# Local attention in another order with its normalisations on ScalarE, and causal attention's projection in twelve pieces between its steps

### What does this kernel compute?

```python
def _layernorm(x, axis=-1, eps=1e-05):
    m = jnp.mean(x, axis=axis, keepdims=True)
    v = jnp.var(x, axis=axis, keepdims=True)
    return (x - m) / jnp.sqrt(v + eps)
...
    # local attention: key 0, and keys within 2 of the query; query 0 sees all keys
    q = (x @ wq.T + bq).reshape(B, S, H, D).transpose(0, 2, 1, 3)
    k = (x @ wk.T + bk).reshape(B, S, H, D).transpose(0, 2, 1, 3)
    v = (x @ wv.T + bv).reshape(B, S, H, D).transpose(0, 2, 1, 3)
    scores = jnp.where(attn_mask[None, None], scores, NEG)
    scores = scores + pos_bias[None, None]
    scores = jnp.where(scores < GATING_THRESHOLD, NEG, scores)
    probs = jax.nn.softmax(scores, axis=-1)
    ctx = jnp.einsum('bhij,bhjd->bhid', probs, v)
...
    # causal attention
    scores = jnp.einsum('bhqd,bhkd->bhqk', q, k) / jnp.sqrt(jnp.float32(HD))
    scores = scores - (m * rel)[None]
    scores = jnp.where(causal_mask[None, None], scores, -jnp.inf)
    attn = jax.nn.softmax(scores, axis=-1)
    out = jnp.einsum('bhqk,bhkd->bhqd', attn, v)
```

### Which lines change?

In local attention the two normalisations that DVE computed as (x - mean) * rstd are computed by ACT as rstd * x + shift, with shift = -mean * rstd from a small DVE instruction; the output's goes into a tile of its own and no longer over y. The loop over batches is written out. The last six query and key tiles of the next batch's projection go between the spreads of the probabilities; the scores of query 0 follow the spreads, and the first group's scores come before the second output projection. The products with keys are issued earlier on DVE. In causal attention the stretch that projected batches 1 to 3 is gone: its four turns and eight products are pieces 0 to 11, one in each step of quad 0 and the first three of quad 1, in the ring of the maxima between the second and the third head. The output of the last block has a tile of its own, and its normalisation is done in quad 2.

The constants, and the local block on PE and ACT:

```diff
+        EARLY = 2
+        TILE_AFTER = {3: 2, 6: 3, 9: 4, 13: 5, 16: 6, 19: 7}
...
+        def batches(front, with_keys, first_scores, rest, outputs):
 
 
             front(0)
             with_keys(0)
-            rest(0, True)
-            with eng.Fori(1, B - 1) as b:
-                rest(b, True)
-            rest(B - 1, False)
+            first_scores(0)
+            for b in range(B):
+                rest(b, b < B - 1)
             outputs(B - 1)
...
+                            if more and i in TILE_AFTER:
+                                project_inputs(b + 1, [TILE_AFTER[i]])
...
                         pe.wait_ge(s_mixed_lo, 2 * b + g + 1)
-                        if more and g == 0:
-                            pe.wait_ge(s_qkv_out, QKV * (b + 1) + QK + 2)
+                        if g == 0:
+                            pe.wait_ge(s_mult, 2 * PRODS * (b + 1))
+                        elif more:
+                            pe.wait_ge(s_g_biased, b + 2)
...
-                    scores(0)
-                    pe.wait_ge(s_y, 2 * b)
+                    scores(b, 1)
                     query0_probs()
-                    scores_by_token(0)
+                    scores_by_token(b, 1)
                     query0_mix()
-                    scores(1)
                     query0_turn()
                     if more:
                         turn_tokens(b + 1, 0)
-                    scores_by_token(1)
                     query0_values()
                     if more:
                         turn_tokens(b + 1, 1)
                     query0_ends()
                     probs_by_feature(0)
                     if more:
-                        project_inputs(b + 1, range(QK))
-                        pe.wait_ge(s_qkv_out, QKV * (b + 1) + QK)
+                        project_inputs(b + 1, range(EARLY))
                     probs_by_feature(1)
                     spread_probs(0)
                     spread_probs(1)
                     if more:
+                        with_keys(b + 1)
                         project_inputs(b + 1, range(QK, QKV))
                     project(0)
+                    if more:
+                        first_scores(b + 1)
                     project(1)
-                    if more:
-                        with_keys(b + 1)
-
-                batches(pe, front, with_keys, rest, lambda b: None)
...
+
+                def tokens_normed(b, g):
+                    act.wait_ge(s_shift, b + 1)
+                    act.wait_ge(s_g_mix, b)
+                    for t in range(GT * g, GT * (g + 1)):
+                        act.activation(xn[:, t, :], x[:, BT * b + t, :], ACT.Identity, bias=shift[:, t:t + 1],
+                                       scale=rstd[:, t:t + 1]).then_inc(s_xn, 1)
...
-                    act.activation(g_exp[:], g_score[:], ACT.Exp, bias=g_small[:, 0:1]).then_inc(s_g_exp, 1)
-                    scores_out(0)
+                    scores_out(b, 1)
                     act.wait_ge(s_g_pt, b + 1)
                     act.activation(g_prob_t[:], banks[:, g_bank[0], 0:BT * 2 * H], ACT.Copy).then_inc(s_g_pt_out, 1)
+                    exponent(0)
                     if more:
                         deviation0(b + 1)
                     act.wait_ge(s_g_mix, b + 1)
                     act.activation(g_mix[:], banks[0:2 * H, g_bank[1], 0:E], ACT.Copy).then_inc(s_g_mix_out, 1)
-                    exponent(0)
-                    scores_out(1)
+                    if more:
+                        tokens_normed(b + 1, 0)
                     act.wait_ge(s_g_mt, b + 1)
                     act.activation(gm_hi[:], banks[:, g_bank[0], 0:KT * 2 * H], ACT.Copy).then_inc(s_g_mt_hi, 1)
+                    high_parts(0)
                     if more:
+                        tokens_normed(b + 1, 1)
                         high_tokens(b + 1, 0)
-                    high_parts(0)
+                    exponent(1)
                     if more:
                         high_tokens(b + 1, 1)
                     act.wait_ge(s_ends_t, b + 1)
                     act.wait_ge(s_spread, 2 * SPREADS * b)
                     act.activation(ends_hi[0:96], banks[0:96, g_bank[0], 0:KT * P], ACT.Copy).then_inc(s_ends_hi, 1)
-                    exponent(1)
+                    if b:
+                        output_deviations(b - 1)
                     probs_out(0)
                     high_parts(1)
+                    if b:
+                        outputs_normed(b - 1, 0)
                     if more:
-                        inputs_out(b + 1, range(QK // 2))
-                    if not is_first(b):
-                        output_deviations(b - 1)
-                    if more:
-                        inputs_out(b + 1, range(QK // 2, QK))
+                        inputs_out(b + 1, range(EARLY))
+                    ends_out(0)
                     probs_out(1)
-                    ends_out(0)
-                    ends_out(1)
+                    if b:
+                        outputs_normed(b - 1, 1)
+                    for i in range(2 * SPREADS):
+                        if i == SPREADS + KT - 1:
+                            ends_out(1)
+                        if more and i in TILE_AFTER:
+                            inputs_out(b + 1, [TILE_AFTER[i]])
                     mixed_high(0)
                     if more:
                         inputs_out(b + 1, range(QK, QKV))
+                        with_keys(b + 1)
+                    outputs_out(0)
                     mixed_high(1)
-                    outputs_out(0)
+                    if more:
+                        first_scores(b + 1)
                     outputs_out(1)
 
                 def output_deviations(b):
                     act.wait_ge(s_var2, GT * 2 * (b + 1))
                     act.activation(std2[:], moments2[:, :, :, 1], ACT.Sqrt, bias=EPS).then_inc(s_std2, 1)
 
-                batches(act, front, lambda b: None, rest, output_deviations)
+                def outputs_normed(b, g):
+                    act.wait_ge(s_shift2, b + 1)
+                    for t in range(GT):
+                        act.activation(z[:, g, t, :], y[:, g, t, :], ACT.Identity, bias=shift2[:, g, t:t + 1],
+                                       scale=rstd2[:, g, t:t + 1]).then_inc(s_yn, 1)
```

DVE of the local block:

```diff
                     dve.wait_ge(s_rstd, b + 1)
-                    dve.wait_ge(s_g_mix, b)
-                    for t in range(BT):
-                        dve.tensor_scalar(xn[:, t, :], x[:, bass.ds(BT * b + t, 1), :].rearrange("p a n -> p (a n)"),
-                                          moments[:, t, 0:1], rstd[:, t:t + 1], ALU.subtract, ALU.mult)\
-                           .then_inc(s_xn, 1)
+                    dve.scalar_tensor_tensor(shift[:], moments[:, :, 0], -1.0, rstd[:], ALU.mult, ALU.mult)\
+                       .then_inc(s_shift, 1)
...
+                    gate(0)
                     if more:
                         token_stats(b + 1)
-                    gate(0)
+                    normalise(0)
                     if more:
-                        tokens_normed(b + 1)
-                    normalise(0)
+                        inverse(b + 1)
+                    gate(1)
...
+                    low_parts(0)
+                    if b:
+                        output_moments(b - 1)
                     if more:
                         low_tokens(b + 1, 0)
-                    low_parts(0)
...
-                    gate(1)
+                    normalise(1)
                     if more:
                         low_tokens(b + 1, 1)
-                    normalise(1)
...
-                    if not is_first(b):
-                        outputs_normed(b - 1)
+                    if b:
+                        output_inverse(b - 1)
                     multiply_values(0)
+                    if more:
+                        heads(b + 1)
                     add_last_offset(dve, b, 0)
+                    dve.wait_ge(s_x, 2 * b)
                     multiply_values(1)
 
                     dve.wait_ge(s_added[0], len(SUMS) * (b + 1))
                     dve.tensor_copy(mixed[:, 0, :, 0:1], ctx0[:]).then_inc(s_mixed0, 1)
                     add_last_offset(dve, b, 1)
+                    if more:
+                        global_scores(b + 1)
                     low_mixed(0)
+                    if more:
+                        multiply_keys(b + 1, 0)
                     add_offsets(dve, b, 1)
                     low_mixed(1)
                     if more:
-                        with_keys(b + 1)
-
-                def outputs_normed(b):
+                        multiply_keys(b + 1, 1)
```

The causal block: where the pieces stand, then PE's piece and ACT's share of it (DVE takes the low part after it in the same way):

```diff
-        y = part_hi[:].bitcast(F32).rearrange("p a n -> p (a n)").rearrange("p (t e) -> p t e", e=E)
+        y = sb("d_y", [P, BT, E])
...
-        def schedule(eng, project_qk, project_v, attend, finish, settle):
-
+        TURNS, PRODUCTS = 4, 8
+
+        def slot_of(unit, project, n):
+
+            if project is None:
```

(180 more changed lines are left out.)

240 lines of the change are left out of this document (129 added, 111 removed).

### Where does the old version spend its time?

How to read it: one execution, slowest core, us unless ns; L and a number is a source line. 1 busy time by engine, 2 the same in 40 slices (tenths; PEclk the granted TensorE clock), 3 DMA queues, 4 the chain that set the end, 5 groups by cost and what they waited for, 6 DMA issues and landing times. The chain is left out here.

```text
span 1730.4 us, 25529 instructions
## 1 busy us (share of the span) xinstructions
PE 1387.4 (80%) x8729; PEld 952.4 (55%) x8729; DVE 1140.1 (66%) x2445; ACT 770.8 (45%) x1317; POOL 513.3 (30%) x571
## 2 busy tenths in 40 slices
PE   2888888765888899956788888888888887558997
PEld 1464545444687788955445454445443542346776
DVE  4677878683344576643976877786778681366886
ACT  2333333222454333312045665665566567455552
POOL 1332515133411455530011212221221223124664
PEclk7888888867999899977578998998999999778999
DMA  4000000006962000019405520542252200010001
GB/s 145 0 1 1 1 0 0 0 1 124 180 133 50 1 1 0 1 48 178 77 2 135 72 41 28 129 56 37 83 91 39 39 2 2 11 40 1 25 25 49
DMA packets 80655, 80.03 MB, mean 46 GB/s; under 512 B 51376, under 2 KB 66528, under 8 KB 77472
## 3 DMA queue, kind: packets, MB, share of 16 engines
q1 hardware_dynamic: 61504, 69.27, 19.3%
q10 hardware_dynamic: 17856, 8.65, 2.6%
q0 software_dynamic: 1184, 0.70, 0.6%
HBM read 56.43 MB, written 20.97 MB: 45 GB/s over the span
## 5 line engine op out<-in xcount | busy, mean ns | idle before, releaser
L1893 ACT ACTIVATE d_prob<-banks 128x512 f32<-128x512 f32 x576 | 313.2, 598 | 235.3 <-PE banks L1707 228.3
L2013 DVE TENSOR_REDUCE d_top<-banks 128x1 f32<-128x512 f32 (+3 forms) x512 | 275.4, 583 | 94.2 <-PE banks L1740 77.0
L2108 POOL TENSOR_SCALAR_AFFINE_SELECT d_prob<-d_prob 128x256 f32<-128x256 f32 (+1 forms) x320 | 115.5, 361 | 553.9 <-ACT d_prob L1893 546.0
L1707 PE MATMUL banks<-d_queries,d_keys 54*128 54x512 f32 (+3 forms) x768 | 151.3, 432 | 51.7 <-ACT d_prob L1893 44.7
L1726 PE MATMUL banks<-d_keys,d_queries 52*128 52x512 f32 (+3 forms) x768 | 154.0, 440 | 41.1 <-DVE d_top_rows L1989 10.3
L1756 PE MATMUL banks<-d_prob,d_value 128*17 128x512 f32 (+3 forms) x1536 | 168.0, 530 | 15.6 <-POOL d_prob L2108 13.2
L1707 PEld LDWEIGHTS banks<-d_queries,d_keys 54*128 54x128 f32 x768 | 68.9, 197 | 193.1 <-ACT d_prob L1893 152.9
L2013 DVE TENSOR_REDUCE d_top_late<-banks 128x1 f32<-128x256 f32 (+3 forms) x256 | 112.2, 481 | 15.8 <-PE banks L1740 15.8
L1726 PEld LDWEIGHTS banks<-d_keys,d_queries 52*128 52x128 f32 x768 | 74.1, 211 | 84.5 <-DVE d_top L2013 32.0
L1281 POOL TENSOR_TENSOR b_h_lo<-b_act_ring,b_h_hi 128x512 fp32r<-128x512 f32 x64 | 84.3, 1326 | 87.3 <-DVE b_h_hi L1264 87.3
L2440 POOL TENSOR_TENSOR f_square<-f_relu 128x512 f32<-128x512 f32 x64 | 85.4, 1359 | 78.6 <-ACT f_relu L2319 78.3
(11 more groups left out here) (356 smaller groups left out, 3502.4 us busy)
## 6 DMA issues: line engine op xcount, KB each, us to landing
d_keys<-d_scratch SPq DMA_DIRECT2D x93, 128.0 KB, 6.5
d_queries<-d_scratch SPq DMA_DIRECT2D x93, 128.0 KB, 8.2
d_scratch<-d_part_hi SPq DMA_DIRECT2D x32, 256.0 KB, 2.1
d_scratch<-d_part_lo SPq DMA_DIRECT2D x32, 256.0 KB, 2.1
c_raw_b<-in_L_ffn_fc_B_dram SPq DMA_DIRECT2D x20, 256.0 KB, 5.9
c_raw_a<-in_L_ffn_fc_A_dram SPq DMA_DIRECT2D x20, 256.0 KB, 3.6
x<-in_L_attn_x_dram SPq DMA_DIRECT2D x4, 1024.0 KB, 9.7
out_dram<-x SPq DMA_DIRECT2D x8, 512.0 KB, 2.9
```

Of the source, the lines that this page charges most:

```text
L1707: last = pe.matmul(banks[:, S_BANK + (first + slot) % BANKS, off:off + G - at], keys[rows, quad, p, kt * P:(kt + 1) * P], queries[rows, qu ...
L1893: act.activation(prob[:, n % PROBS, h, :], banks[:, S_BANK + i % BANKS, :], ACT.Exp)\
L2013: dve.tensor_reduce(out, banks[:, MAX_BANK + (HEADS * n + h) % max_ring(unit), off * P:(off + width) * P], AX_X, ALU.max, negate=True)\
L2108: pool.affine_select(out=tri, in_=tri, pattern=pattern, compare_op=ALU.is_ge, fill=0.0, base=0, channel_multiplier=-1).then_inc(s_causal, 1)
```

### How long did it take before?

| | us |
|---|---|
| median of 3 runs | 1747.2 |
| lowest, highest | 1733.53, 1747.96 |
| the profiled execution's own time | 1732.18 |
| its span | 1730.4 |

### What was predicted before the run?

The prediction took DVE to set local attention's batches, with PE the next limit, and a projection stretch to hold up causal attention: 40 + 19 - 3 = 56 us off about 1746 gave 1690 us, range 1668 to 1722.

### Did it help?

The kernel now needs 1.4% less time.

The changed kernel takes 1711.87 us (median of 4 runs, 1705.59 to 1723.48) against 1744.2 us before (4 runs, 1733.53 to 1747.96): a ratio of 0.9855 with a 95% interval of 0.9815 to 0.9896. By the medians that is 32 us less, by the ratio about 25, and the two profiled executions differ by 26.6. Executions of one kernel differ by up to 1.4%, with the granted clock (the changed kernel: 1705.59 us at 0.893, 1723.48 us at 0.874), so small differences are read in the traces, and of the kernel with local attention alone changed the profiled execution was a slow one (1721.61 us, median 1702.62), from which only the length of a turn is read.

A forecast was written before the change was run, and what follows sets the result against it.

The forecast's parts named there:

- 16 in causal attention: Causal attention: 19 us saved by replacing the projection stretch with pieces, less 3 us given back for batch 1's statistics.
- Local attention, 12 us a turn and 40 us in all: Local attention: 12 us saved in each of three turns of 85.25 us, plus 4 for the last batch.
- The 4 us put down for the last batch: Local attention's last batch: 4 us saved, beside 12 us for each of three turns.
- What would bring it: Local attention: DVE sets a batch; normalisations moved to ACT take off 2.67 and 4.79 us, closed waits another 4 to 7.
- the tiles between the spreads only as a risk: Local attention: projection tiles set between spreads can make the value products wait for PE; no size given.
- Causal attention, 17.5 us of stretch against 11 us of pieces, 6.5 saved in each of three batches: Causal attention: pieces fill steps' idle time, eight products still cost most of 1.38 us each; 19 us saved in all.
- That DVE would wait for ACT behind the fifth tile: Causal attention: a fifth tile in a three-bank ring makes DVE wait for ACT; no size given.
- Statistics of batch 1 beside the first maxima, 3 us given back: Causal attention: batch 1's statistics, now beside maxima alone, cost 3 us of the gain.
- The strongest way to the other side: Causal attention: low PE clock, held banks, 36 us a batch, costing 55; local gains 40: about 1762 us; slower-by-over-1% chance 0.04.

### Why was the prediction right or wrong?

The prediction was 1690 us, in a range of 1668 to 1722, from 40 us gained in local attention and 16 in causal attention. Measured were 1711.87 us, 32 less than before by the medians and about 25 by the ratio. The time lies in the range and the direction is right, but the gain is about half of the 56 us that were forecast. **The main cause of the measured outcome:** local attention gained 38 us in the trace, as its new order lets PE project the next batch between the spreads that DVE consumes (with six projection tiles put back ahead of the spreads, a turn of 72.6 us took 81.2, and the kernel 1736.61 us, as long as before). Causal attention gave back 14 us in the trace: its twelve pieces cost about what the removed stretch had cost, the output's normalisation was moved to a place where it costs more, the stretch with batch 1's statistics in it grew by 5 us, and the last batch took 4 us more at a lower granted clock of PE. With local attention changed alone the kernel took 1702.62 us, 9 less than with both changes; the intervals of these two overlap, so that causal attention lost rests on the traces: from its first to its last exponential 620.5 us in the one of the kernel before, and 628.9, 631.1 and 631.9 in the three that hold the changed causal block.

- **Local attention, 12 us a turn and 40 us in all: the size was right.** A turn, from one gating of query 0's scores to the next, went from 85.0 to 72.6 us, and to the start of causal attention 38.2 us were saved. The 4 us put down for the last batch did not come: from its gating of query 0's scores to causal attention it took 436.1 us before and 434.7 after, the second block with it.
- **What would bring it: wrong, so the right size was luck in part.** The step held that DVE sets the turn and that the 7.5 us of normalisation taken off it were most of the gain. With them back on DVE in the new order the turn was 74.6 us, only 2.0 longer, though DVE did 6.5 us more, and the kernel took 1715.27 us. With the six tiles put ahead of the spreads the turn was 81.2 us, 8.6 longer, and the kernel 1736.61 us, a ratio of 0.9984 to the kernel before. There DVE waited 14.94 us for PE ahead of the value products; in the kernel before it had waited 1.88 us in that place, after 4.79 us of normalisation. Taking the work off DVE without moving the tiles had turned it into a wait. The 3.8 us by which that turn was still shorter than 85.0 belong to the normalisations and the rest of the order together; they are not separated. DVE was busy 70 us of 85, but its work and PE's stood one behind the other; a busy share of 83% was read as a bound of its own. The prediction saw the tiles between the spreads only as a risk. PE's granted clock in a turn also rose, from 0.82 to 0.91, and its matmuls took 61.5 us instead of 71.3; how much of the gain is owed to that is not separated, as one turn of the same local code took 77.4 us at 0.84.
- **Causal attention, 17.5 us of stretch against 11 us of pieces, 6.5 saved in each of three batches: this term failed.** In the third batch the gap before quad 1 fell by 15.35 us; the pieces lengthened quad 0 by 13.9 us over a quad without them, and quad 1 by 3.6: 17.5 us paid, not 11. Of the 2.2 us that a product adds to its step (5.15 against 2.94), PE's six matmuls are about 1.4. The rest was a loop through steps of three engines: piece, high part on ACT 0.60, low part on DVE 0.69, one maximum 0.65, then scores and mix. With the piece ahead of the mix a step took 4.67 us, and with one matmul of six it still took 4.20. I counted matmul time less idle time; PE's idle time in a step was waiting for that same ring, and a piece adds to the wait. That DVE would wait for ACT behind the fifth tile was said but given no price: it waited 1.94 us in the product step that was followed through the trace.
- **The three batches were not alike.** Quads 0 and 1 together became 6.0, 1.4 and 3.9 us shorter, 11.3 of the 19 forecast. In the second and third of them quad 0 had also lost the output's normalisation, which made it 5.3 us shorter in the last batch, where there are no pieces; with the same 5.3 taken off, by my estimate the pieces saved 6.0 us in the first batch and cost 3.9 and 1.4 in the others. The first batch's gain is not all theirs either: PE's granted clock in its quad 0 was 0.78 before and 0.88 after.
- **A term that was not in the sum: the output's normalisation in quad 2.** Quad 2 grew by 6.0 and 8.7 us in the second and third batch, and PE's granted clock there fell from 1.00 to 0.91 and 0.83. With the normalisation back in quad 0 these two were 30.64 us again at 1.00, quad 0 grew by 0.3 us at most, and the kernel took 1700.04 us. In the last batch quad 2 grew by 9.8 us, but that isn't shown to be the normalisation's: with it back in quad 0 the last batch took 9.8 us more still, 5.0 in quad 0 and the rest in its last two units, at granted clocks of 0.76 and 0.50.
- **Statistics of batch 1 beside the first maxima, 3 us given back:** measured 5.2, from the clearing of the value tile to the first exponential, where DVE had 3.4 us more to do.
- **The strongest way to the other side,** steps longer by 3 us at PE's low clock, did not come about: the steps with pieces grew by 0.3 to 2.4 us in the third batch, and the granted clock in the units with pieces was 0.88 to 1.00.

### What carries over to other kernels?

Before work is taken off a busy engine, ask what it waits for just after: here 6.5 us of DVE's work were worth 2 us of a turn, and six PE tiles moved from ahead of DVE's stretch to between its instructions were worth 8.6. A piece put into a ring that three engines pass in turn costs its own time and its way through the ring, so place it where the other engines' parts run beside work of the first (ahead of the mix, the product of probabilities and values, it was 0.5 us a step cheaper), and put small side work beside such pieces, where it was nearly free (0.3 us at most).

### What did the runs show of the hardware that was not expected?

In the last batch's third quad PE has no maxima to compute. In the changed kernel PE waited 2.38 us there for ACT, which loaded two tables, and behind that wait matmuls that had taken 0.50 us took 0.79: the granted clock had fallen. The first two windows are that unit in the changed kernel; the second fence is the same unit before, without the normalisation, and the unit behind it:

```profile
1396.10:1412.50 16.40, 11.07 (x93) 4.33 (x93) 6.62 (x29) 11.76 (x20) 4.82 (x13) 0.90 0.02 4
1412.50:1432.20 19.70, 16.01 (x60) 4.65 (x60) 4.45 (x8) 11.33 (x22) 7.49 (x10) 0.51 0.00 1
```

```profile
1430.20:1456.50 26.30, 19.06 (x153) 6.86 (x153) 2.96 (x11) 20.26 (x38) 7.15 (x20) 1.00 0.01 2
1456.50:1484.50 28.00, 21.39 (x151) 7.52 (x150) 1.36 (x4) 19.76 (x38) 6.81 (x19) 0.87 0.01 2
```

0.51 is the lower of the two levels, 1.2 GHz, and the unit took 36.15 us against 26.4. The drop is not owed to the normalisation alone: with that in quad 0, the last two units have the same work as in the kernel before on PE, DVE and ACT, and took 31.7 and 37.0 us at 0.76 and 0.50, against 26.4 and 28.0 at 1.00 and 0.87. The same instructions took 14 us more at the lower clock (68.7 against 54.4), as much as causal attention's whole loss. What made the clock fall there and not in the kernel before stays open.

A switch to the square root and back is two table loads of 1.28 us, with 0.21 us for the root between them: 2.83 us from the end of one exponential to the start of the next, in the changed kernel's quad 2 of the last batch. The Trainium skill, ScalarE: Activation LUTs, section What ACT_TABLE_LOAD costs, states about 1283 ns for a load and some 1380 ns of drain with it, 2.66 us a switch. The load agrees with the trace; the drain doesn't show here: two switches would be 5.3 us, an estimate by that page's figure, where the trace has 2.83, and the measurement decides.
